# Graph layer with residual norm: three of the last products on GpSimd, and the last block's first product in another place

### What does this kernel compute?

```python
def _layer_norm(h, g, b):
    mu = mean(h); var = mean((h - mu) ** 2)
    return (h - mu) * rsqrt(var + 1e-5) * g + b

msg = relu(x[src] + edge_attr) + 1e-7        # 50000 edges, 64 channels
m = segment_max(msg, dst)
e = exp(msg - m[dst])
alpha = e / segment_sum(e, dst)[dst]
out = segment_sum(alpha * msg, dst) + x      # 50000 nodes
h = relu(_layer_norm(out @ W1.T + b1, g1, be1))    # 64 -> 128
y = h @ W2.T + b2                                  # 128 -> 64
return _layernorm(x + y)
```

### What does the change do?

In blocks 45, 46 and 47 the last product (z times z_inv) is done by GpSimd, behind its gathers, and counted on a semaphore of its own, `pool_normed`; VectorE leaves those three out, and the store and ScalarE wait for the new semaphore. In the last block, the copy of the transposed sums on ScalarE goes ahead of block 47's square, and its first product on TensorE goes ahead of block 47's variance product. Its halves change banks: the first half's second product goes to bank 0, the second half's to bank 7, and only the latter waits for block 47's sum. Before the last block's second products TensorE runs eight more matmuls, `keep_clock`, into the variance bank, whose results nothing reads; they wait for the last block's two `Ln`.

```diff
@@ -105,6 +105,7 @@
     BLOCKS_FOUND = 13
     PAIRS_FOUND = 14
     AHEAD = 4
+    POOLED = 3
     MERGED = 12
     RE = 4
     R = 8
@@ -320,6 +321,7 @@
         zlog_made = sem("zlog_made")
         zinv_made = sem("zinv_made")
         normed = sem("normed")
+        pool_normed = sem("pool_normed")
         out_stored = [sem(f"out_stored{i}") for i in range(R)]
 
 
@@ -380,9 +382,9 @@
                 return [(i, slice(i, i + 1), slice(i, K, 2)) for i in range(2)]
             return [(0, slice(0, 2), slice(0, K))]
 
-        def y_of(i):
-
-            return y_ps if i == 0 else ot_ps
+        def y_of(s, i):
+
+            return ot_ps if s.known and s.j == NB - 1 and i == 0 else y_ps
 
         block = ctx.enter_context(nc.Block())
 
@@ -494,6 +496,15 @@
             sp.wait_ge(mid_stored, 16)
             sp.sem_inc(rows_ready, 1)
 
+            def result_of(s):
+
+                if s.known and NB - POOLED - 1 <= s.j < NB - 1:
+                    sp.wait_ge(pool_normed, s.j + POOLED + 2 - NB)
+                elif s.known and s.j == NB - 1:
+                    sp.wait_ge(normed, NB - POOLED + 1)
+                else:
+                    wait(sp, normed, s.j + 1)
+
             def nodes(slot):
                 s = slot.step(0)
                 if s and not (s.known and s.j < R):
@@ -506,7 +517,7 @@
                         sp.dma_start(x_in[:, s.slot, :, :], node_rows(x, s.j)).then_inc(x_here[s.slot], 16)
                 s = slot.step(-9)
                 if s:
-                    wait(sp, normed, s.j + (2 if s.known and s.j == NB - 1 else 1))
+                    result_of(s)
                     if s.known and s.j == NB - 1:
                         for p0, p1 in last_parts:
                             sp.dma_start(last_rows(out, p0, p1), res[p0:p1, s.slot % 4, :, :]).then_inc(out_stored[s.slot], 16)
@@ -574,6 +585,12 @@
                         out=agg[:, j % AHEAD, 2 * q:2 * q + 2, :].rearrange("p k c -> p (k c)"), out_offset=None, in_=seg_rows[:, :],
                         in_offset=bass.IndirectOffsetOnAxis(ap=pair_row[:, j, q:q + 1], axis=0),
                     ).then_inc(agg_here[j % R], 16)
+
+            for j in range(NB - POOLED - 1, NB - 1):
+                pool.wait_ge(out_stored[(j - 4) % R], 16 * ((j - 4) // R + 1))
+                pool.wait_ge(zinv_made, j + 1)
+                nc.gpsimd.tensor_tensor(res[:, j % 4], z[:, j % 4], z_inv[:, j % 2].rearrange(
+                    "p (k a) -> p k a", a=1).broadcast_to((P, K, C)), ALU.mult).then_inc(pool_normed, 1)
 
         @block.vector
         def _(dve):
@@ -905,7 +922,7 @@
                     for i, _h, k in pieces(s):
                         n = len(range(*k.indices(K)))
                         dve.wait_ge(y_made, s.j + 1 + i)
-                        v.tensor_tensor(z[:, s.slot % 4, k], y_of(i)[:, 0:n * C].rearrange("p (k c) -> p k c", k=n),
+                        v.tensor_tensor(z[:, s.slot % 4, k], y_of(s, i)[:, 0:n * C].rearrange("p (k c) -> p k c", k=n),
                                         x_in[:, s.slot, k], ALU.add).then_inc(z_made, 1)
                         dve.wait_ge(z_made, s.j + 1 + i)
                         v.tensor_reduce(z_sum[:, s.slot % 2, k], z[:, s.slot % 4, k], AX_X, ALU.add).then_inc(z_summed, 1)
@@ -921,6 +938,8 @@
                     if not t.known or t.j >= 0:
                         dve.wait_ge(out_stored[t.slot], 16 * t.turn + 16)
                     for i, _h, k in pieces(s):
+                        if s.known and NB - POOLED - 1 <= s.j < NB - 1:
+                            continue
                         n = len(range(*k.indices(K)))
                         dve.wait_ge(zinv_made, s.j + 1 + i)
 
@@ -932,6 +951,12 @@
         @block.tensor
         def _(pe):
             t = nc.tensor
+
+            def keep_clock(bank, n):
+
+
+                for i in range(4 * n):
+                    t.matmul(bank[:, i % 4 * P:i % 4 * P + P], ident[:, :], center[:, :], start=True, stop=True)
 
             pe.wait_ge(consts_made, 1)
             for a in range(3):
@@ -1030,6 +1055,16 @@
             pe.wait_ge(a_made, NI)
             pe.wait_ge(weighed, NI)
 
+            def first_layer(s):
+
+                pe.wait_ge(o_copied, s.j + 1)
+
+                wait(pe, h_scaled, s.j - 1)
+                for half in range(2):
+                    ins = t.matmul(h_ps[:, s.slot % 2, half, :], w1_t[half * C:half * C + C, :],
+                                   o_t[half * C:half * C + C, s.slot % 2, :], start=True, stop=True)
+                ins.then_inc(h_made, 1)
+
             def nodes(slot):
                 s = slot.step(0)
                 if s:
@@ -1041,17 +1076,24 @@
                     ins.then_inc(o_turned, 1)
                 s = slot.step(-3)
                 if s:
-                    wait(pe, z_made, s.j)
+                    if s.known and s.j == NB - 1:
+                        pe.wait_ge(hlog_made, NB + 1)
+                        keep_clock(var_ps[:, 0, :], 2)
                     for i, _h, k in pieces(s):
+                        if not (s.known and s.j == NB - 1 and i == 0):
+                            wait(pe, z_made, s.j)
                         ks = range(*k.indices(K))
                         n = len(ks)
-                        t.matmul(y_of(i)[:, 0:n * C], ones_b[:, :], b2_part[:, :].rearrange("p (a c) -> p a c", a=1).broadcast_to((3, n, C)),
+                        t.matmul(y_of(s, i)[:, 0:n * C], ones_b[:, :], b2_part[:, :].rearrange("p (a c) -> p a c", a=1).broadcast_to((3, n, C)),
                                  start=True, stop=False, skip_group_check=True)
                         pe.wait_ge(h_relu, s.j + 1 + i)
                         for a, m in enumerate(ks):
-                            ins = t.matmul(y_of(i)[:, a * C:(a + 1) * C], h_n[:, s.slot % 2, m % 2, m // 2 * P:(m // 2 + 1) * P],
+                            ins = t.matmul(y_of(s, i)[:, a * C:(a + 1) * C], h_n[:, s.slot % 2, m % 2, m // 2 * P:(m // 2 + 1) * P],
                                            w2_t[:, :], start=False, stop=(a == n - 1), skip_group_check=True)
                         ins.then_inc(y_made, 1)
+                s = slot.step(0)
+                if s and s.known and s.j == NB - 1:
+                    first_layer(s)
                 s = slot.step(-1)
                 if s:
                     wait(pe, hlog_made, s.j)
@@ -1061,14 +1103,8 @@
                             ins = t.matmul(var_ps[:, half, :], mean_w[:, :], sq[:, s.slot % 2, half, :], start=True, stop=True)
                         ins.then_inc(var_made, 1)
                 s = slot.step(0)
-                if s:
-                    pe.wait_ge(o_copied, s.j + 1)
-
-                    wait(pe, h_scaled, s.j - 1)
-                    for half in range(2):
-                        ins = t.matmul(h_ps[:, s.slot % 2, half, :], w1_t[half * C:half * C + C, :],
-                                       o_t[half * C:half * C + C, s.slot % 2, :], start=True, stop=True)
-                    ins.then_inc(h_made, 1)
+                if s and not (s.known and s.j == NB - 1):
+                    first_layer(s)
 
             pipeline(pe, nodes, NB, R, 0, 3)
 
@@ -1164,7 +1200,16 @@
             act.wait_ge(late_filled, 32)
             act.dma_start(seg_rows[MID_ROW:MID_ROW + 2, :], mid_rows[:, :]).then_inc(mid_stored, 16)
 
+            def turned_copy(s):
+
+                act.wait_ge(o_turned, s.j + 1)
+                wait(act, h_made, s.j - 1)
+                a.activation(o_t[:, s.slot % 2], ot_ps, ACT.Copy).then_inc(o_copied, 1)
+
             def nodes(slot):
+                s = slot.step(0)
+                if s and s.known and s.j == NB - 1:
+                    turned_copy(s)
                 s = slot.step(-1)
                 if s:
                     act.wait_ge(h_made, s.j + 1)
@@ -1172,10 +1217,8 @@
                     for i, h, _k in pieces(s):
                         a.activation(sq[:, s.slot % 2, h], h_ps[:, s.slot % 2, h], ACT.Square, bias=b1_c[:, 0:1]).then_inc(sq_made, 1)
                 s = slot.step(0)
-                if s:
-                    act.wait_ge(o_turned, s.j + 1)
-                    wait(act, h_made, s.j - 1)
-                    a.activation(o_t[:, s.slot % 2], ot_ps, ACT.Copy).then_inc(o_copied, 1)
+                if s and not (s.known and s.j == NB - 1):
+                    turned_copy(s)
                 s = slot.step(-4)
                 if s:
                     wait(act, zvar_made, s.j - 1)
@@ -1190,7 +1233,10 @@
                         a.activation(hv, hv, ACT.Relu, bias=vecs[:, 2:3], scale=vecs[:, 1:2]).then_inc(h_relu, 1)
                 s = slot.step(-4)
                 if s:
-                    wait(act, normed, s.j - 1)
+                    if s.known and s.j - 2 >= NB - POOLED - 1:
+                        act.wait_ge(pool_normed, s.j - 2 + POOLED + 2 - NB)
+                    else:
+                        wait(act, normed, s.j - 1)
```

### Where does the old version spend its time?

One profiled execution on the slowest core, in us unless ns is written; L12 is line 12 of the kernel. 1 busy time (PEld: TensorE's weight loads), 2 busy tenths in 40 slices (PEclk: granted clock), 3 DMA queues, 4 the chain that ended last, 5 costly groups with the idle time before them and its releaser, 6 DMA issues.

```text
span 810.3 us, 13731 instructions
## 1 busy us (share of the span) xinstructions
PE 662.4 (82%) x3362; PEld 393.7 (49%) x3362; DVE 718.7 (89%) x1268; ACT 658.2 (81%) x1234; POOL 589.2 (73%) x602
## 2 busy tenths in 40 slices
PE   1277887787777878886777887699999999999995
PEld 1244554444544444454444444356555565655554
DVE  4789999999999989898989888478999999999987
ACT  0577987887978877787777773499999999999996
POOL 7777777777777777777777775777777777777720
PEclk9999999999999988899989888699999999999997
DMA  6454444544445444444444434534444454444421
GB/s 104 56 137 111 107 105 104 130 116 106 104 104 129 117 104 104 104 104 105 104 104 104 102 80 126 155 99 143 137 138 139 136 149 125 150 136 138 125 66 63
DMA packets 143134, 92.51 MB, mean 114 GB/s; under 512 B 69749, under 2 KB 121159, under 8 KB 143067
## 3 DMA queue, kind: packets, MB, share of 16 engines
q1 hardware_dynamic: 117910, 65.58, 28.1%
q0 software_dynamic: 18816, 25.73, 15.8%
q10 hardware_dynamic: 6378, 0.90, 0.8%
HBM read 53.35 MB, written 39.84 MB: 115 GB/s over the span
## 4 chain that ended last, share of the span: by engine, by line
POOL 45%; ACT 26%; issue 23%; PE 3%; DVE 2%; DMA 1%; ACTq 1%; POOLq 0%; SPq 0%; DVEq 0%
POOL rows_in L556 45%; ACT state L1206 6%; ACT state L1173 6%; ACT same_bc L1190 5%; ACT work L1184 3%; ACT state L1178 3%; ACT z_log L1196 2%; PE psum L1061 1%; PE psum L1052 1%; DMA rows_in<-in_x_dram,src_idx 0%; PE psum L1069 0%; ACT z_inv L1199 0%; DMA src_slot<-in_src_dram 0%; PE psum L974 0%; DVE z_var L902 0%
## 5 line engine op out<-in xcount | busy, mean ns | idle before, releaser
L556 POOL DMA_INDIRECT rows_in<-in_x_dram,src_idx x368 | 347.9, 946 | 112.2 <-issue 111.6
L573 POOL DMA_INDIRECT agg<-seg_rows,pair_row x196 | 213.7, 1090 | 65.1 <-issue 58.8
L1124 ACT ACTIVATE off_p<-node_ids,minus_p 128x128 bf16<-128x128 bf16 x392 | 119.2, 389 | 27.9 <-issue 27.9
L974 PE MATMUL psum<-state,ident 128*128 128x512 f32 x98 | 68.5, 786 | 60.2 <-DVE state L770 60.2
L1052 PE MATMUL psum<-w_t,same_bc 128*128 128x64 f32 x784 | 99.9, 281 | 0.0
L1052 PEld LDWEIGHTS psum<-w_t,same_bc 128*128 128x128 f32 x784 | 92.9, 194 | 11.3 <-issue 11.3
L1061 PE MATMUL psum<-state,mean_w 128*128 128x512 f32 x196 | 95.9, 611 | 1.9 <-ACT state L1173 1.9
L886 DVE SCALAR_TENSOR_TENSOR same_bc<-psum,b_c,state 128x1024 f32<-128x1024 f32 (+1 forms) x50 | 63.0, 1262 | 25.6 <-ACT state L1208 25.6
L1117 ACT ACTIVATE psum<-psum 128x512 f32<-128x512 f32 x49 | 28.5, 582 | 69.9 <-PE psum L978 69.6
L770 DVE TENSOR_TENSOR_SCAN state<-same_bc,state,psum 128x512 f32<-128x512 f32 x49 | 62.2, 1270 | 19.5 <-PE psum L1018 19.3
L815 DVE TENSOR_SCALAR hot_c<-col_ids,dst_c 128x196 bf16<-128x196 bf16 x392 | 76.2, 287 | 1.6 <-issue 1.4
(11 more groups left out here) (187 smaller groups left out, 1274.9 us busy)
## 6 DMA issues: line engine op xcount, KB each, us to landing
seg_rows<-row_out SPq DMA_DIRECT2D x98, 256.0 KB, 2.9
rows_in<-in_x_dram SPq DMA_DIRECT2D x48, 256.0 KB, 2.8
out_dram<-row_out SPq DMA_DIRECT2D x48, 256.0 KB, 2.4
rows_in<-in_edge_attr_dram SPq DMA_DIRECT2D x91, 128.0 KB, 2.5
rows_in<-in_x_dram,src_idx POOLq DMA_INDIRECT x368, 2.5
agg<-seg_rows,pair_row POOLq DMA_INDIRECT x196
rows_in<-in_edge_attr_dram ACTq DMA_DIRECT2D x6, 128.0 KB, 4.6
seg_rows<-in_x_dram SPq DMA_DIRECT2D x1, 512.5 KB
```

Of the source, the lines that this page charges most:

```text
L556: nc.gpsimd.indirect_dma_start(out=x_src[:, slot, k, half, :], out_offset=None, in_=x, in_offset=bass.IndirectOffsetOnAxis(ap=which, axis= ...
L573: nc.gpsimd.indirect_dma_start(out=agg[:, j % AHEAD, 2 * q:2 * q + 2, :].rearrange("p k c -> p (k c)"), out_offset=None, in_=seg_rows[:, : ...
L974: t.matmul(drop_ps[:, s.slot % 2, :], ident[:, :], state[:, 0, late(s.slot)], start=True, stop=False, skip_group_check=True)
L1124: ins = a.activation(off_p[:, 2 * k + half, :], node_ids[:, :], ACT.Abs, bias=minus_p[:, bass.ds(h.j * G + k, 1), half])
```

### What were the times without the change?

| what | value |
|---|---|
| time, median of 3 | 812.36 us (811.62 to 812.39) |
| profiled execution's own time | 812.1 us |
| its span | 810.3 us |
| busy share of the span: PE, DVE, ACT, POOL | 82%, 89%, 81%, 73% |

### Faster or slower?

The kernel now needs 0.64% more time.

The changed kernel took 817.28 us (median of 6, 816.39 to 818.35) against 812.34 us before (median of 6, 811.62 to 812.42): a ratio of 1.0064, 95% interval 1.0054 to 1.0075. It is slower, by 4.9 us. The profiled execution took 817.67 us and its span is 815.9 us.

What follows compares the result with a forecast made beforehand. The prediction had VectorE set the pace at the end; 1.0 to 1.4 us of gain against 0.8 us of ScalarE delay came to about 0 to -0.4 us, likeliest 812.2 us, range 811.0 to 813.3.

Steps and rivals of the forecast that it cites:

- GpSimd's products are off the path: Last products of blocks 45 to 47 on GpSimd: claimed to cost nothing, no later VectorE step needing them within 2 us.
- GpSimd's product takes twice its fill or more: Estimate for a two-input product on GpSimd, from its 128x512 fill of 0.52 us: twice that or more.
- the way to the other side: GpSimd's products hold back VectorE and ScalarE's delay is paid in full: 1.5 to 2 us more, 814.2 us; slower 0.05.
- some 0.6 us per product taken from VectorE: VectorE's end: the two earlier products taken off were each to open some 0.6 us of room before the last.
- delays the logarithm by 0.8 us: Block 47 on ScalarE: logarithm starts near 790.05 instead of 789.26, running on through exponential, scaling and centring.
- the 0.40 us wait for the second product goes: Last block on VectorE: separate banks and filler matmuls bring second products forward, removing its wait of 0.40 us.
- ready at the lower clock too: Last block's second products on TensorE: at the lower clock eight took 1.97 us, so in time either way.
- VectorE's last steps follow one another with one wait of 0.40 us: Last two blocks: VectorE sets the pace, its only wait being 0.40 us for the last block's second product.
- The sum: Freed VectorE time against ScalarE's delay, followed to the kernel's end: about 0 to -0.4 us.
- 1.0 to 1.4 us of gain: Kernel's end: products taken off VectorE and the removed 0.40 us wait, taken alone, bring about 1.0 to 1.4 us.

### Why was the prediction wrong?

The main cause of the slowdown is the end of GpSimd's program. Each engine closes with a DRAIN, and the program ends when all have done so. GpSimd's DRAIN is over 8.9 to 9.0 us after its last operation or its last wait, in every trace: after the last gather at 775.4 (784.3), after the last product at 806.73 (815.7). Before the change that was 26 us ahead of the program's end; after it SyncE, which was ready once the last store had landed, stood 3.1 us for it. A single fill of 128x1 on GpSimd at 805.2 us, with all the rest as before, took 817.87 us against 812.03, and a bare wait in its place took 816.71; the change took 817.28 against 812.34. The DRAIN is not all of the change's loss: counted from the start of VectorE's scaling of block 46, the last store was itself issued 1.8 us later, and SyncE's last wait grew from 0.2 to 3.1 us, together the 4.7 us of the profiles. Without the DRAIN the time would have been, as an estimate, 812.36 + 1.8 = 814.2 us, and that too lies above the range of 811.0 to 813.3.

Point by point:

- That GpSimd's products are off the path, as no later step of VectorE needs them within 2 us: this is the step that failed. The product was followed to the engines that read its result, and not to the end of its own engine's program. The profile before could have raised the question: GpSimd was idle from 775.4 on, and its closing DRAIN ended only at 784.3. The Trainium skill, in PSUM — Partial Sum Buffer, section Engine vs sequencer instructions, says that a drain waits for the engine to go fully idle. The measurement goes further: with only a wait in GpSimd's queue the engine had been idle for 30 us, and the DRAIN still took 8.9 us.
- That GpSimd's product takes twice its fill or more: it took 1.04 us and the fill of 128x512 0.52, right.
- That GpSimd holds back VectorE and ScalarE's delay is paid in full was named as the way to the other side, at 1.5 to 2 us more in all (814.2 us), with 5 in 100 for a slower time. It happened, and at about this price, as the last store went out 1.8 us later. VectorE was held each time: the centring, which reads two operands in SBUF, took 1.16, 1.36 and 1.28 us for 0.69, 0.69 and 0.42, 2.0 us more in all. In each case it ended 0.28 or 0.55 us behind GpSimd's product. The Trainium skill, SBUF — State Buffer, section Who interferes with whom, has it so: "A DVE instruction with two SBUF inputs contends with a GpSimd instruction that reads SBUF", not with one that only writes. The traces agree on both sides: with fills of 0.95 us at the same moments the centrings took 0.69, 0.69 and 0.43 us, and the mean, with one input from SBUF, kept its 0.69 us where the first two products began under it (the first at 796.95, with the mean running from 796.66 to 797.35). The gain of the change, some 0.6 us per product taken from VectorE, was thus given back. A GpSimd instruction that reads one tile alone was not run.
- That the last block's first product ahead of block 47's variance product delays the logarithm by 0.8 us: the mechanism was right and the size was off. It was 1.2 us, both in the whole change and with the products left on VectorE. TensorE's variance product began 1.06 us after the other one and ran for 1.99, and ScalarE stood for 1.41 us. The logarithm starts 0.4 us behind the variance product's end in both traces (788.87 to 789.26 before, 790.97 to 791.37 after); the prediction put it right behind that end in the new order, and so lost 0.4 us.
- That the 0.40 us wait for the second product goes: right. With the filler matmuls the granted clock was 1.00 (2.4 GHz) between 798.4 and 803.4, and eight second products took 1.10 us for 1.97; VectorE did not wait for them. That they would be ready at the lower clock too was not tried, as no run has the new banks without the fillers. With the change made whole but for GpSimd's products the time was 812.82 us, ratio 1.0008 (0.9996 to 1.0019), and from the start of block 46's scaling the last store was issued 0.7 us later. By the prediction's own terms, 0.8 us of delay less 0.40 of wait, it would be 0.4; with the measured delay of 1.2 it is 0.8.
- That VectorE's last steps follow one another with one wait of 0.40 us: the timeline before has two more waits on ScalarE, and the prediction left them out.

```profile
801.42 0.69 DVE L902 TENSOR_REDUCE z_var<-work 128x8 f32<-128x512 f32 x1 [0.23 <-ACT work L1184]
...
806.76 0.78 DVE L927 TENSOR_TENSOR row_out<-work,z_inv 128x256 f32<-128x256 f32 x2 [0.41 <-ACT z_inv L1199]
```

- The sum: 1.0 to 1.4 us of gain less 0.8 of delay is -0.2 to -0.6 us, where the prediction wrote 0 to -0.4 and gave no term for the rest. Neither figure has a term for GpSimd's DRAIN or for the hold.

The loss can be added up in the profiles, counted from the start of VectorE's scaling of block 46. With the order of before, z_inv of block 47 would have let GpSimd start at 17.28 us (with fills in place of the products the third one did start at 17.26, and the span ended at 27.3); with a product of 1.04, a DRAIN that ends 9.0 later and 0.2 to the end the span would end at 27.5, which is 2.8 us more than the 24.7 of before. With the three products alone GpSimd's third one started at 17.98, 0.7 us later: that is the second centring, held by 0.67 us, whose result block 47's square waits for. In the whole change it started at 19.20: the new order cost 1.2 us. That is 2.8 + 0.7 + 1.2 = 4.7 us, the difference of the two profiles; the medians differ by 4.9. The split between products and order rests on one profile of each kernel. The medians cannot tell it: the kernel with the three products alone took 817.02 us, no less than the whole change, but its interval reaches from 2.8 to 5.7 us above the kernel before, and the sum by the profiles, 3.5, lies in it.

What was shown is that a late end of GpSimd alone, by a fill or a wait, costs as much as the change, and that the whole change with GpSimd's products two blocks earlier costs 1.1 us (813.47 us against 812.37), of which some 0.7 is the new order's. What GpSimd does in those 9 us was not tried; every kernel here had run gathers on GpSimd earlier, and whether a program without them pays the 9 us was not tried either. The kernel with the three products alone spread from 814.18 to 817.37 us, and why it does was not found either.

### What carries over to other kernels?

GpSimd, though idle for long, was not free at the end of this program: before work is given to it there, add its closing DRAIN to the work's end and compare that with the landing of the last store. In the trace, look at the closing DRAIN of every engine and at SyncE's last wait, as the busy rows show neither. And in these traces a product of two SBUF tiles on GpSimd held VectorE's centring, which reads two SBUF tiles, each time that they met, so moving 0.6 us off VectorE may give nothing.

### What did the runs show of the hardware?

- GpSimd's DRAIN at the end of the program took 8.9 us behind a bare wait, and ended 8.9 to 9.0 us behind a fill of 0.10 us, a product of 1.04 us or the last gather. VectorE's DRAIN took 0.46 us and ScalarE's 0.24.
- The profile put SyncE's wait at the end down to TensorE's queue, though TensorE's DRAIN had ended at 803.4 and the wait at 815.8. Why that queue is named is not shown; the DRAIN rows tell which engine was late.
- VectorE's centring was blocked, not slowed: beside the product it got through 0.14 us of its own time (0.42 less 0.28, or 0.69 less 0.55), whether the two lay over one another for 0.61, 0.81 or 1.00 us, and did the rest (0.28 or 0.55 us) when the product had ended.
